# Two of four weight clips per round moved on VectorE, from the first half of an attention round to behind the output projection's evacuations

## Chip, cores and metric

The kernel runs on the 8 cores of one Trainium2 chip, the same program on each core with its own half of one batch row. The metric is the device time in microseconds (us) of the slowest core. No core waits for another.

## The reference

The layer adds two branches to its input, both fed by the same layer norm:

```python
xn = _layernorm(x)                       # x: (4, 4096, 1024) float32
x = x + attn(xn, ...) + ffn(xn, w_gate, w_up, w_down)
# attn: 16 heads, local window of 128; 4 latent heads over 64 pooled tokens; a gate mixes both; out_w
# ffn:
q_w = clip(round(w / mean|w|), -1, 1) * mean|w|          # each of w_gate, w_up, w_down
q_x = round(x * 127 / max|x|) / (127 / max|x|)           # per token
y = q( silu(q_x(xn) @ gate.T) * (q_x(xn) @ up.T) ) @ down.T
```

The point that matters here is the weight quantisation: each of the three 4096 x 1024 matrices needs the mean of its absolute values before it can be rounded and clipped to -1, 0, 1.

## The kernel before

Each core owns 2048 tokens, 16 tiles of 128. The program has three stages, with all engines meeting between them: layer norm and transposes (0 to about 165 us), attention (to about 626 us), feed-forward (to the end). The change is in the attention stage.

**Rounds.** The stage is a loop `for t in range(NT + 1)`, written out by hand for each engine; semaphores alone order the engines among each other. In round t TensorE (`pe_attn`) computes scores and values of tile t, the projections q, k, v of tile t + 2, and the gating and the output projection of tile t - 1. Each engine runs its own list strictly in order.

**VectorE in a round (`dve_attn`).** First half: the gate of tile t - 1, `row_max(t, 0)`, the latent scores, `row_max(t, 1)`, `k_copy`, clips number 2 and 3 of round t - 1 (`wd_clips(t - 1, 2, 4)`, L1113), `m1` (L1117), `pt_copy` (L968), `m2` (L1125), further copies, `row_max(t, 2)` and `(t, 3)`, `q_copy` (L914). Second half: `o_copy(0)` and `o_copy(1)` (L1032; these take the output projection, TensorE L845, out of PSUM), `pt_copy(t, 2)`, clip 0 of round t (L1173), `v_copy` (L924), `r_copy` (L1039), `pt_copy(t, 3)`, `r_copy`, clip 1 of round t (L1180), `v_copy`, `rq_copy`.

**The weights beside it.** SyncE (`sp_attn`, L625) loads eight pieces of 128 x 1024 float32 (512 KB) per round into a ring of four buffers, `slabA`. ScalarE (`piece`) either sums the absolute values of a piece (L1209) or, for the down matrix once its mean is known, rounds it to integers (L1214), after which VectorE clips it into `WD` (L1049). `SPLIT` sets how many of a round's eight pieces are of which kind: rounds 0 to 5, 13 and 15 have eight absolute sums; rounds 6 to 12 and 14 have four absolute sums and then four roundings (pieces 4 to 7), whose clips are numbered 0 to 3. ScalarE's order in a round is: exponentials, pieces 0 and 1, copies, exponentials `(t, 2)` and `(t, 3)` (L1223), pieces 2, 3 and 4, `values_copy(t, 2)` (L1234), piece 5, `values_copy(t, 3)`, pieces 6 and 7, the gate's exponential (L1248).

**Who frees a buffer.** Piece p may be loaded when piece p - 4 has been used. SyncE waits for that, in order, ahead of each load (L617 for an absolute sum, L619 for a clip):

```python
u, k = divmod(p - 4, 8)
if k < SPLIT[u][0]:
    e.wait_ge(abs_done, ABS0[u] + k + 1)
else:
    e.wait_ge(wd_clip, CNV0[u] + k - SPLIT[u][0] + 1)
```

So the clips 0 to 3 of round t - 1 free the buffers of the pieces 0 to 3 of round t. GpSimd (L1287) stores the attention output of a tile after the two `o_copy`.

**TensorE in the second half.** Output projection (L845), `p_turn(t, 2)` (L688), `v_chunk` (L641), `remote(0)` (L706), `p_turn(t, 3)`, `values(t, 2)` (L698), then `remote(1)` (L706), which waits for VectorE's first `v_copy`, `v_chunk` (L641), `values(t, 3)`, which waits for ScalarE's `values_copy(t, 2)`, the latent query chunk (L656) and the scores of round t + 1.

Of the kernel before, what the change touches and what calls it, by code (L numbers as in the profile page):

```python
# [40 lines left out]
def build_nc():  # L41
# [558 lines left out]
    def slab_ints(buf):  # L600

        return buf.bitcast(I16).rearrange(
            "p (n two) -> p n two", two=2)[:, :, 0]
# [297 lines left out]
    def dve_attn(e):  # L901
# [62 lines left out]
        def pt_copy(t, g):  # L964
            e.wait_ge(t_mm, 4 * t + g + 1)
            if 4 * t + g >= 2:
                e.wait_ge(a_mm, 4 * t + g - 1)
            e.tensor_copy(PT[:, g % 2, :, :].rearrange("p a n -> p (a n)"),  # L968
                          pb[4].bitcast(BF16)).then_inc(pt_evac, 1)
# [59 lines left out]
        def o_copy(half, k):  # L1029
            e.wait_ge(o_mm, 2 * k + half + 1)  # L1030
            sl = slice(512 * half, 512 * half + 512)
            e.tensor_tensor(out=obuf[:, k % 2, sl], in0=pb[7 - half][:, :],  # L1032
                            in1=xres[:, k % 2, sl],
                            op=Alu.add).then_inc(o_evac, 1)
# [7 lines left out]
        def wd_clips(t, k0, k1):  # L1042
            for k in range(k0, min(k1, SPLIT[t][1])):
                c = CNV0[t] + k
                p = 8 * t + SPLIT[t][0] + k

                e.wait_ge(rq_mm, c // 2 + 1)
                e.wait_ge(wd_round, c + 1)
                e.tensor_scalar(out=WD[:, c, :],  # L1049
                                in0=slab_ints(slabA[:, p % 4, :]),  # L1050
                                scalar1=1.0, scalar2=-1.0, op0=Alu.min,
                                op1=Alu.max, saturate=False
                                ).then_inc(wd_clip, 1)

        gs = 0
        for t in range(NT + 1):
# [53 lines left out]
            if nxt:  # L1110
                k_copy(pb[7], 0, t + 2)
            if prev:
                wd_clips(t - 1, 2, 4)  # L1113
                e.wait_ge(gstep, gs)
                if t >= 2:
                    e.wait_ge(mt_mm, 2 * (t - 1))
                e.tensor_tensor(  # L1117
                    out=m1[:, :].rearrange("p (h d) -> p h d", h=NH),
                    in0=AVs[:, :, 0:64], in1=ga[:, :].unsqueeze(
                        2).broadcast_to([128, NH, HD]),  # L1120
                    op=Alu.mult).then_inc(m1_done, 1)
# [42 lines left out]
            if prev:  # L1164
                k = t - 1
                e.wait_ge(xr_in[k % 2], 16 * (k // 2 + 1))
                if k >= 2:
                    e.wait_ge(o_out[k % 2], 16 * (k // 2))
                o_copy(0, k)
                o_copy(1, k)  # L1170
            if now:
                pt_copy(t, 2)
                wd_clips(t, 0, 1)  # L1173
# [391 lines left out]
    def vector_program(e):  # L1565
        dve_ln(e)
        stage_end(e, dve_done)
        stage_start(e, 1)
        dve_attn(e)
        stage_end(e, dve_done)  # L1570
        stage_start(e, 2)
        dve_ffn(e)
# [151 lines left out]
```

## Time and profile before

| | us |
|---|---|
| median of 3 runs | 1419.33 (1414.09, 1419.33, 1420.19) |
| the profiled execution | 1413.53 |
| its span on the slowest core (7), first to last instruction | 1412.0 |
| spans of the eight cores | 1387.8 to 1412.0 |
| busy in the span: TensorE, VectorE, ScalarE | 1169.6, 730.5, 617.2 |
| attention stage, starts of the first `o_copy` from round to round | 24.7 (rounds without clips), 26.3 (rounds 7 to 12) |

The profile's busy shares are averages over three stages. For this change only the attention rounds count, so the rows below are mostly from the timeline, which lists each engine's instructions in order of time with the idle time in front of each and what ended it. All rows are of core 7. The engines' short names in them: PE is TensorE, PEld its weight loads, DVE VectorE, ACT ScalarE, POOL GpSimd, SPq SyncE's issues; PEclk is TensorE's granted clock as a share of full speed. A stretch gives busy us and instruction counts per engine in the order PE, PEld, DVE, ACT, POOL.

### The profile page before, as it was taken

The numbers are of one execution on the slowest core, as the hardware profiler recorded it, in microseconds if no ns is written. First come the engines' busy times: TensorE is split into PE (matmuls) and PEld (weight loads), VectorE is DVE, ScalarE is ACT, GpSimd is POOL, SyncE is SP. The second block draws the span as 40 slices with busy tenths as digits, with TensorE's granted clock in tenths as the row PEclk, the third lists the DMA queues.
The fourth block names the chain that finished last, engine by engine and source line by source line (L and its number), as shares of the span: only waits on it lengthen the run. The fifth ranks groups of instructions, "written<-read, shape, count | busy, mean of one in ns | idle before, by whom it ended". The sixth has DMA issues, their size and how long they took to land.

```text
span 1412.0 us, 24891 instructions; the slowest of 8 cores (1387.8 to 1412.0 us)
## 1 busy us (share of the span) xinstructions
PE 1169.6 (83%) x9088; PEld 651.6 (46%) x9088; DVE 730.5 (52%) x1332; ACT 617.2 (44%) x961; POOL 119.1 (8%) x134
## 2 busy tenths in 40 slices
PE   0524689999998899723887999999999999999987
PEld 0212266767666667411333444444444444444443
DVE  4556567877888788714565333334333343333321
ACT  1648437777777667717785422122221222221300
POOL 1285000000000000000000000000000000000010
PEclk9755699999999999966898999999999999999998
DMA  9997516757666666539893011011110111100010
GB/s 208 212 219 217 167 37 184 241 178 242 190 199 210 191 195 231 176 110 318 264 292 117 0 38 33 6 38 38 38 38 0 38 38 38 38 31 1 31 60 30
DMA packets 54727, 174.13 MB, mean 123 GB/s; under 512 B 6352, under 2 KB 8656, under 8 KB 54608
## 3 DMA queue, kind: packets, MB, share of 16 engines
q1 hardware_dynamic: 43488, 145.28, 33.4%
q0 software_dynamic: 11120, 27.27, 8.0%
q8 instruction: 75, 1.23, 0.4%
q14 instruction: 44, 0.36, 0.1%
HBM read 162.03 MB, written 20.97 MB: 130 GB/s over the span
## 4 chain that ended last, share of the span: by engine, by line
PE 66%; DVE 11%; DMA 9%; ACT 6%; issue 6%; SPq 1%; DVEq 0%; ACTq 0%; POOLq 0%; POOL 0%; PEldq 0%; PEld 0%
PE psum L1505 14%; PE psum L1507 14%; PE psum L1518 8%; PE psum L1520 8%; DMA xb<-x_own 5%; PE psum L633 5%; PE psum L641 4%; PE psum L845 4%; ACT slab L1356 3%; DMA slab<-wg_l 2%; PE psum L1493 2%; PE psum L688 1%; DVE smax L960 1%; DMA xb<-x_other 1%; PE psum L706 1%
## 5 line engine op out<-in xcount | busy, mean ns | idle before, releaser
L1505 PE MATMUL psum<-WG,XQ 128*128 128x512 fp8e4 x1024 | 396.5, 387 | 56.4 <-DVE WU L1400 54.1
L1507 PE MATMUL psum<-WU,XQ 128*128 128x512 fp8e4 x1024 | 396.0, 387 | 0.0
L1366 ACT ACTIVATE sg_sb<-psum,gsc 128x512 f32<-128x512 f32 x128 | 87.3, 683 | 452.3 <-PE psum L1505 452.3
L1518 PE MATMUL psum<-WD,xh 128*128 128x512 fp8e4 x512 | 197.1, 385 | 6.4 <-DVE yb L1453 6.4
L1520 PE MATMUL psum<-WD,xh 128*128 128x512 fp8e4 x512 | 197.1, 385 | 0.0
L1423 DVE SCALAR_TENSOR_TENSOR H<-psum,usc,sg_sb 128x512 f32<-128x512 f32 x128 | 95.9, 749 | 193.8 <-ACT sg_sb L1366 193.8
L1505 PEld LDWEIGHTS psum<-WG,XQ 128*128 128x128 bf16 x1024 | 101.9, 100 | 182.3 <-issue 69.6
L1507 PEld LDWEIGHTS psum<-WU,XQ 128*128 128x128 bf16 x1024 | 101.7, 99 | 121.6 <-issue 8.7
L1412 DVE TENSOR_SCALAR xh<-psum 128x1024 bf16<-128x1024 f16 x64 | 41.3, 687 | 218.2 <-PE psum L1493 218.2
L633 PE MATMUL psum<-XN,Wqkv 128*128 128x128 bf16 x2112 | 132.2, 222 | 24.1 <-DVE lsf L1105 22.0
L633 PEld LDWEIGHTS psum<-XN,Wqkv 128*128 128x128 bf16 x2112 | 123.4, 99 | 27.8 <-issue 27.4
L1223 ACT ACTIVATE P<-psum,smax 128x256 bf16<-128x256 f32 x256 | 98.5, 483 | 31.2 <-DVE smax L960 31.2
L1209 ACT ACTIVATE slabA<-slabA 128x1024 f32<-128x1024 f32 x96 | 101.9, 1082 | 11.4 <-DMA slabA<-wu_l 4.8
L1356 ACT ACTIVATE slab<-slab,wsc 128x1024 int16<-128x1024 f32 x64 | 85.6, 1419 | 26.2 <-DMA slab<-wg_l 24.2
L1428 DVE TENSOR_REDUCE hmax<-H 128x1 f32<-128x512 f32 x128 | 87.8, 686 | 13.6 <-DVE H L1423 0.5
L1518 PEld LDWEIGHTS psum<-WD,xh 128*128 128x128 bf16 x512 | 50.8, 99 | 68.8 <-issue 10.2
L1520 PEld LDWEIGHTS psum<-WD,xh 128*128 128x128 bf16 x512 | 50.8, 99 | 61.9 <-issue 3.4
L960 DVE TENSOR_REDUCE smax<-psum 128x4 f32<-128x1024 f32 x64 | 76.6, 1218 | 2.3 <-PE psum L677 1.0
L1374 ACT ACTIVATE H<-H,sh_t 128x1024 f32<-128x1024 f32 x64 | 67.9, 1137 | 5.5 <-DVE sh_t L1444 5.5
L641 PE MATMUL psum<-Wqkv,XN 128*128 128x512 bf16 x272 | 63.9, 379 | 0.0
L845 PE MATMUL psum<-Wout,mixT 128*128 128x512 bf16 x256 | 59.9, 388 | 1.4 <-ACT mixT L1264 1.4
L1553 POOL DMA_DIRECT2D y<-yb x16 | 9.2, 572 | 598.4 <-DVE yb L1453 598.4
(161 smaller groups left out, 1384.8 us busy)
## 6 DMA issues: line engine op xcount, KB each, us to landing
slabA<-wd_l SPq DMA_DIRECT2D x64, 512.0 KB, 7.1
slabA<-wg_l SPq DMA_DIRECT2D x32, 512.0 KB, 7.8
slabA<-wu_l SPq DMA_DIRECT2D x32, 512.0 KB, 7.4
slab<-wg_l SPq DMA_DIRECT2D x32, 512.0 KB, 6.6
slab<-wu_l SPq DMA_DIRECT2D x32, 512.0 KB, 6.3
xb<-x_own SPq DMA_DIRECT2D x16, 512.0 KB, 24.2
xb<-x_other SPq DMA_DIRECT2D x16, 512.0 KB, 8.7
xres<-x_own SPq DMA_DIRECT2D x16, 512.0 KB, 9.4
```

What stands on the lines that cost most here:

```text
L633: inst = e.matmul(bank[:, 128 * oc:128 * oc + 128], Wqkv[:, kk, c0:c0 + 128], XN[:, j, kk, :], start=(kk == 0), stop=(kk == 7))
L641: inst = e.matmul(bank[:, :], XN[:, j, kk, :], Wqkv[:, kk, c0:c0 + 512], start=(kk == 0), stop=(kk == 7))
L845: inst = e.matmul(pb[7 - half][:, :], mixT[:, kk, :], Wout[:, kk, 512 * half:512 * half + 512], start=(kk == 0), stop=(kk == 7))
L960: e.tensor_reduce(out=smax[:, g % 2, :], in_=s_view(g % 2), axis=AX.XY, op=Alu.max, negate=True).then_inc(mx_done, 1)
L1209: e.activation(out=buf, in_=buf, func=AFT.Abs, accum_out=absS[:, idx:idx + 1]).then_inc(abs_done, 1)
L1223: inst = e.activation(out=P[:, g % 2, i, :].rearrange("p (b j) -> p b j", b=2), in_=s_view(g % 2)[:, i, :, :], func=AFT.Exp, bias=smax[:, ...
L1356: e.activation(out=slab_ints(buf), in_=buf, func=AFT.Copy, scale=wsc[:, 1 + (idx % 8) // 4: 2 + (idx % 8) // 4]).then_inc(slab_round, 1)
L1423: e.scalar_tensor_tensor(out=hp, in0=pb[2 + i % 2][:, :], scalar=usc[:, t:t + 1], in1=sg_sb[:, i % 2, :], op0=Alu.mult, op1=Alu.mult).then ...
L1505: gi = e.matmul(bg[:, :], XQ[:, t % 4, kk, :], WG[:, nt, kk, :], start=(kk == 0), stop=(kk == 7))
L1507: ui = e.matmul(bu[:, :], XQ[:, t % 4, kk, :], WU[:, nt, kk, :], start=(kk == 0), stop=(kk == 7))
L1518: e.matmul(pd[:, 0:512], xh[:, k % 2, kc, :], WD[:, kc, 0:512], start=(kc == 0), stop=(kc == 31))
L1520: inst = e.matmul(pd[:, 512:1024], xh[:, k % 2, kc, :], WD[:, kc, 512:1024], start=(kc == 0), stop=(kc == 31))
```

## The change

Clips 2 and 3 of round t - 1 leave their place between `k_copy` and `m1`. Clip 2 now stands between the two `o_copy`, clip 3 behind the second. Both still act on the same data and raise the same semaphore `wd_clip`, in the same order. Clips 0 and 1, SyncE's program and ScalarE's program stay as they are. Clips 2 and 3 exist for the rounds of `SPLIT` with four roundings, so the change moves instructions in the rounds t = 7 to 13 and t = 15: 16 of the 32 clips.

```diff
             if prev:
-                wd_clips(t - 1, 2, 4)
                 e.wait_ge(gstep, gs)
                 if t >= 2:
                     e.wait_ge(mt_mm, 2 * (t - 1))
...
                 o_copy(0, k)
+                wd_clips(t - 1, 2, 3)
                 o_copy(1, k)
+                wd_clips(t - 1, 3, 4)
             if now:
                 pt_copy(t, 2)
                 wd_clips(t, 0, 1)
```

## Rows read from the trace of the kernel before

**Rows 1.** The page: busy times, and two of the rows in 40 slices.
```profile
PE 1169.6 (83%) x9088; PEld 651.6 (46%) x9088; DVE 730.5 (52%) x1332; ACT 617.2 (44%) x961; POOL 119.1 (8%) x134
DVE  4556567877888788714565333334333343333321
PEclk9755699999999999966898999999999999999998
```

**Rows 2.** First halves of rounds 6, 7: length, busy by engine, clock, DMA share, GB/s.
```profile
345.87:360.41 14.54, 13.27 (x209) 11.20 (x207) 12.96 (x24) 10.83 (x28) 0.00 (x0) 1.00 0.76 246
371.16:386.90 15.74, 13.46 (x210) 11.26 (x208) 14.16 (x25) 10.78 (x27) 0.00 (x0) 1.00 0.69 219
```

**Rows 3.** Timeline of VectorE, round 8, around the clips in the first half.
```profile
402.03 1.28 DVE L1049 TENSOR_SCALAR WD<-slabA 128x1024 fp8e4<-128x1024 int16 x2
403.23 1.22 DVE L1117 TENSOR_TENSOR m<-AVs,ga 128x1024 bf16<-128x1024 f32 x1
```

**Rows 4.** SyncE's waits from 370 to 480 us, and its issues in round 8.
```profile
SPq L619 <- DVE WD L1049: 48.4, 16, 8.1
...
402.78 0.93 SPq L625 DMA_DIRECT2D slabA<-wg_l  x2
404.33 1.51 SPq L625 DMA_DIRECT2D slabA<-wd_l  x2
```

**Rows 5.** Timeline, second half of round 8: VectorE, ScalarE, GpSimd, TensorE.
```profile
413.24 0.69 DVE L1032 TENSOR_TENSOR obuf<-psum,xres 128x512 f32<-128x512 f32 x1 [0.99 <-PE psum L845]
413.33 1.10 ACT L1209 ACTIVATE slabA<-slabA 128x1024 f32<-128x1024 f32 x1
...
414.96 0.69 DVE L1032 TENSOR_TENSOR obuf<-psum,xres 128x512 f32<-128x512 f32 x1 [1.03 <-PE psum L845]
...
415.42 1.48 ACT L1214 ACTIVATE slabA<-slabA,wsc 128x1024 int16<-128x1024 f32 x1
...
416.19 0.53 POOL L1287 DMA_DIRECT2D attn_scr<-obuf  x1 [25.80 <-DVE obuf L1032]
...
417.00 0.69 DVE L1049 TENSOR_SCALAR WD<-slabA 128x1024 fp8e4<-128x1024 int16 x1 [0.74 <-ACT slabA L1214]
...
417.75 0.41 PE L698 MATMUL psum<-vext,PT 128*128 128x66 bf16 x8
...
418.43 0.59 PE L706 MATMUL psum<-RVO,lpT 128*128 128x512 bf16 x2 [0.28 <-DVE vext L924]
```

**Rows 6.** Loads (L625): four of round 8, one beside a store, all of core 7.
```profile
DMA to landing us min/median/max: 6.4/7.9/8.2
...
DMA to landing us min/median/max: 10.4/10.4/10.4
...
DMA to landing us min/median/max: 3.8/7.4/12.6
```

**Rows 7.** TensorE restarts: its gap, and stretches with the granted clock (PEclk).
```profile
612.12 0.26 PE L819 MATMUL psum<-identb,m 128*128 128x128 bf16 x1 [10.63 <-DVE m L1125]
...
612.12:618.97 6.85, 6.03 (x26) 3.05 (x27) 0.49 (x1) 1.17 (x2) 0.00 (x0) 0.50 0.00 0
...
684.87:690.65 5.78, 5.78 (x14) 2.02 (x15) 2.25 (x4) 1.94 (x2) 0.00 (x0) 0.50 0.96 311
701.40:704.30 2.90, 2.90 (x7) 1.01 (x8) 2.28 (x4) 1.97 (x2) 0.00 (x0) 0.50 0.98 308
```

**Rows 8.** Timeline, rounds 13 and 15: the first o_copy, the last pieces, the gate.
```profile
545.57 0.69 DVE L1032 TENSOR_TENSOR obuf<-psum,xres 128x512 f32<-128x512 f32 x1 [0.99 <-PE psum L845]
...
556.22 0.20 ACT L1248 ACTIVATE et<-zt 128x16 f32<-128x16 f32 x1
...
595.91 0.69 DVE L1032 TENSOR_TENSOR obuf<-psum,xres 128x512 f32<-128x512 f32 x1 [1.25 <-PE psum L845]
...
608.44 0.17 DVE L1087 TENSOR_SCALAR et<-et 128x16 f32<-128x16 f32 x1 [5.82 <-ACT et L1248]
```

**Rows 9.** The chain that ended last, end of round 15: what the gate hung on.
```profile
599.11 7.89 DMA slabA<-wu_l
```

## The prediction

> **What bounds the kernel now.** I read the page first and then went by stage, since the average says little: TensorE is busy 83% of the span, VectorE 52%, but in the attention stage, where the change is, VectorE's slices stand at 7 and 8 tenths and TensorE's granted clock at 9 (90% or more) [rows 1]. To see what the two clips cost where they are I compared two neighbouring rounds by stretches. Round 6 has no clips in its first half and takes 14.54 us from the first row maximum to the first `o_copy`; round 7 has two and takes 15.74. Their difference is 1.20, and VectorE's busy time differs by the same 1.20 [rows 2]. The timeline confirms it: from the first clip's start (402.03) to the start of `m1` (403.23) are 1.20 us, with nothing idle between [rows 3]. So VectorE bounds the first half, and the clips are on the path there.
>
> In the second half it is otherwise. VectorE stands idle 0.99 us ahead of the first `o_copy`, 1.03 ahead of the second and 0.74 ahead of clip 0: TensorE and then ScalarE bound it [rows 5]. Read only so far, the change moves two clips from a full engine into gaps.
>
> The third thing to read is who waits for a clip. SyncE spends 48.4 us in 16 waits on clips between 370 and 480 us [rows 4]. In round 8 it issues the load of piece 2 at 402.78, right behind the end of the first of the two clips, and piece 3's after the second; the loads of pieces 4 and 5, whose buffers are freed otherwise, come behind these two in SyncE's order, at 404.33 and about a us later [rows 3, 4]. These four take 6.4 to 8.2 us to land [rows 6], so the last is there at about 413.6. ScalarE takes piece 2 at 413.33 and, with piece 3 between, piece 4 at 415.42, back to back [rows 5]. The loads are hidden, piece 2 by some 4 us (402.78 + 6.4 = 409.2 against 413.33), and that cover is what the change takes away.
>
> **The change part by part.** I set s as the start of the first `o_copy` (413.24 in round 8).
>
> 1. *Removed from the first half:* 1.20 us per round, all on the path [rows 2, 3]. Eight rounds (7 to 13 and 15): -9.6 us.
>
> 2. *The clips in their new place.* `o_copy(0)` takes 0.60 from start to next start, the pitch at which clips follow each other too. Clip 2 runs from s + 0.60 to s + 1.29, inside the gap of 1.03 before `o_copy(1)` at s + 1.72 [rows 5]: free. Clip 3 delays `pt_copy(t, 2)` by 0.6, but behind that VectorE idles 0.74 for ScalarE, and TensorE's next use of it comes after `remote(0)`; nothing here, at most 0.6 if ScalarE had not been later still.
>
> 3. *The loads behind them.* SyncE now issues piece 2 at T = s + 1.35, instead of 10.5 us before s. Piece 3 waits for clip 3 (issued T + 1.7), pieces 4 and 5 are stuck behind it: T + 2.2 and T + 2.7. GpSimd's store goes out at s + 2.95 [rows 5], in the midst of them. For landing I have 6.4 to 8.2 with four loads in flight, 10.4 for one beside the store, and 3.8 as the shortest of all on this core [rows 6]. Piece 2 has the queues to itself at first: 5.5. For piece 4 I take 7.5, a little under the rows, since it stands third of four in a shorter burst but beside the store: T + 9.7.
>
> 4. *ScalarE.* It is ready for piece 2 at s + 0.1 and now waits until about s + 6.9; piece 3 follows on landing, piece 4 starts at T + 9.8 = s + 11.15 and takes 1.5 [rows 5]. VectorE's clip 0, next in its order, waits for that rounding: it starts at s + 12.7 instead of s + 3.76 (417.00 - 413.24) [rows 5]. That is +8.9. Queued behind clip 0 on VectorE are the first `v_copy`, `r_copy` and the `pt_copy`; TensorE's `remote(1)` waits for `v_copy` [rows 5], and `v_chunk`, `values(t, 3)` and the next scores stand behind that. The whole rest of the round shifts by the full +8.9. Pieces 6 and 7 are issued after pieces 2 and 3 (about s + 8 and s + 10.5) and are wanted at s + 17 and later: hidden, with a us or so to spare.
>
> 5. *TensorE's clock.* TensorE finishes `values(t, 2)` at about s + 4.9 and stands still until `v_copy` ends at s + 14: a gap of over 9 us. The nearest row is the gap of 10.63 us in the last round: the granted clock is at 0.50 (1.2 GHz) at the restart and stays there for 6.85 us; two shorter gaps in the feed-forward stage leave 5.78 and 2.90 us at 0.50 [rows 7]. Taking 4.3 us of work at half speed, 2.1 are lost, and from `remote(1)` to the next row maximum TensorE is the path. Ends: 0, if it overlaps other waits, and 3.4 (half of 6.85).
>
> A round of 7 to 12 (own clips, both effects): -1.2 + 8.9 + 2.1 = +9.8; six of them +58.8.
>
> 6. *Round 13* (eight absolute sums, no clip 0): VectorE isn't held, but ScalarE is. Piece 3 is used at s + 10.6, so piece 7 is issued at s + 10.7, lands at about s + 17.9, and the gate's exponential comes at s + 19 instead of s + 10.65 (556.22 - 545.57) [rows 8]; I allow 0.4 us of slack: +7.9 - 1.2 = +6.7.
>
> 7. *Round 15* ends in a chain that hangs on piece 7's load already: issued at 599.11, 7.89 us, then the gate, for which VectorE idles 5.82 [rows 8, 9]. It is now issued at s + 10.65 instead of s + 3.2 (+7.45), lands in 6.5, since the store is gone by then (-1.4), less the 1.2: +4.8.
>
> **Sum:** 58.8 + 6.7 + 4.8 = +70.3 on the profiled execution's 1413.5, so 1484. That execution lies 5.8 under the median of the three runs; I add half of it and predict **1487 us**.
>
> **A rule of the Trainium skill against my landing times.** The four loads of round 8 take 6.4 to 8.2 us [rows 6]. The Trainium skill (DMA: Bandwidth & Descriptors, section on the anatomy of one DMA) gives a DMA about 2.0 us fixed plus its bytes at 436 GB/s, so 3.2 us for 512 KB as an estimate, and the more for what shares the engines; by that piece 4 would land near T + 7.5 and the sum be some 13 us less. The shortest load of the trace, 3.8, comes near it; the median, 7.4, does not. Its case is held by the fast-landing rival, whose time comes from rows alone.
>
> **The rivals.**
>
> *Fast landing.* Mechanism: rounds get longer, so fewer transfers of this core and of its neighbours are in flight, and the late loads land sooner than today's. If piece 4 lands at T + 8.0 and the clock costs 1.4 (half of 2.9) a round: 6 x 2.4 = 14 less, and 2 in the two other rounds: about 1469. For it: the 3.8 in the rows. Against: four loads and a store still fall into 3 us.
>
> *Clock cost hidden.* The gap comes, but the restart's loss is not on the path: 6 x 2.1 = 12.6 less, 1474.
>
> *Slow landing.* The store and four loads share the queues as at 10.4 [rows 6]: piece 4 at T + 12.6, and the half clock lasts its 6.85: 6 x (2.9 + 1.3) = 25 more, with 2 for the other rounds: 1514.
>
> *Faster after all.* Place: ScalarE's pieces 2 to 4. If the loads did not hang on the moved clips, or were there when ScalarE comes, only term 1 would stay: 1419 - 9.6 = 1410. It decides at piece 4's start: it may slip by 1.2 us, to s + 3.4, before the round is longer than today; but its load is issued only at s + 3.5. SyncE's wait on clips and the issue right behind the clip [rows 4] speak against it.
>
> **Chances.** Forecast (1475 to 1500) 0.55; fast landing 0.17; clock hidden 0.09; slow landing 0.15; faster after all 0.02; no change that can be told 0.02. About 0.5%, 7 us, is what a measurement of this kernel can tell from no change. The range reaches from the two low cases together (1463) to the slow one (1514). Faster 0.02, same 0.02, slower 0.96.
>
> **What would show it.** In the changed kernel's rounds 7 to 12: first half near 14.5 us (step 1); SyncE's load of piece 2 at 1.35 us behind the first `o_copy` (step 3); ScalarE idle some 7 us on a DMA ahead of piece 2, and VectorE's idle ahead of clip 0 near 9 instead of 0.74 (step 4); a TensorE gap over 9 us ahead of `remote(1)`, and PEclk at half for some us after it (step 5); starts of `o_copy(0)` 36 us apart instead of 26.3; pieces 6 and 7 without idle time ahead. In round 15 the gate's exponential at s + 18. What would make it wrong: loads landing in 4 us, which takes 2 to 3 us off each round, or a second load chain, through pieces 6 and 7 or through pieces 0 and 1 of the next round, that I judged hidden and that is not.

## The result, and the profile after

The changed kernel takes 1487.81 us in the median, against 1417.55 before: a ratio of 1.0503, 95% interval 1.0463 to 1.0543. It is slower, by 70 us; 1487 was forecast, with a range of 1463 to 1514. In some executions, whatever the kernel, the cores of one die show a lower clock and the time is longer; medians count these executions, ratios and intervals leave them out. The profiled execution has a span of 1483.3 us on its slowest core, which is now core 4 (before: core 7, 1412.0).

The page of the changed kernel: busy times, the slices that answer to [rows 1], and the costliest group of pieces.

```profile
PE 1183.7 (80%) x9088; PEld 659.0 (44%) x9088; DVE 734.6 (50%) x1332; ACT 617.3 (42%) x961; POOL 119.0 (8%) x134
DVE  4467468787555655672356533333334333333421
PEclk9755799999888888897679899999999999999999
L1210 ACT ACTIVATE slabA<-slabA 128x1024 f32<-128x1024 f32 x96 | 101.6, 1074 | 77.3 <-DMA slabA<-wu_l 46.0
```

No engine has more instructions than before. TensorE is busy longer all the same: on core 4 its 9088 matmuls took 1163.8 us before and take 1183.7 now, while VectorE (733.4 and 734.6) and ScalarE (615.3 and 617.3) stay within 2 us. VectorE's slices in the attention stage fell from 7 and 8 tenths to 5 and 6, the granted clock fell from 9 tenths to 8, and ScalarE now idles 77.3 us ahead of its absolute sums, where the page of before had 11.4. Every engine waits more, and TensorE is slower as well.

The second half of round 10 on core 4, from the timeline; it answers to [rows 5] (round 8 before). The first `o_copy` starts at s = 498.54.

```profile
498.54 0.69 DVE L1032 TENSOR_TENSOR obuf<-psum,xres 128x512 f32<-128x512 f32 x1 [0.99 <-PE psum L845]
499.15 0.68 DVE L1049 TENSOR_SCALAR WD<-slabA 128x1024 fp8e4<-128x1024 int16 x1
500.27 0.69 DVE L1032 TENSOR_TENSOR obuf<-psum,xres 128x512 f32<-128x512 f32 x1 [0.43 <-PE psum L845]
500.88 0.68 DVE L1049 TENSOR_SCALAR WD<-slabA 128x1024 fp8e4<-128x1024 int16 x1
501.47 0.68 DVE L968 COPY PT<-psum 128x1024 bf16<-128x1024 bf16 x1
511.57 0.69 DVE L1049 TENSOR_SCALAR WD<-slabA 128x1024 fp8e4<-128x1024 int16 x1 [9.41 <-ACT slabA L1215]
...
504.33 1.06 ACT L1210 ACTIVATE slabA<-slabA 128x1024 f32<-128x1024 f32 x1 [5.53 <-DMA slabA<-wu_l]
...
508.73 1.06 ACT L1210 ACTIVATE slabA<-slabA 128x1024 f32<-128x1024 f32 x1 [3.25 <-DMA slabA<-wu_l]
...
510.04 1.43 ACT L1215 ACTIVATE slabA<-slabA,wsc 128x1024 int16<-128x1024 f32 x1 [0.16 <-DMA slabA<-wd_l]
...
513.01 1.01 PE L706 MATMUL psum<-RVO,lpT 128*128 128x512 bf16 x2 [9.55 <-DVE vext L924]
513.82 2.97 PE L641 MATMUL psum<-Wqkv,XN 128*128 128x512 bf16 x8
```

Read it in the order of the waits. The clips fit where they were put: the gap ahead of the second `o_copy` shrank from 1.03 to 0.43, the pitch of one clip. Then ScalarE waits 5.53 us on a DMA for piece 2 and 3.25 for piece 3; VectorE waits 9.41 for the rounding of piece 4, ahead of clip 0; TensorE waits 9.55 for the `v_copy` behind clip 0. Before, the first two waits were not there and VectorE's was 0.74.

SyncE's issues of that round, and the landings of the loads of pieces 2 and 4; they answer to [rows 4] and [rows 6].

```profile
499.91 2.05 SPq L625 DMA_DIRECT2D slabA<-wu_l  x2
502.05 8.22 SPq L625 DMA_DIRECT2D slabA<-wd_l  x4
...
DMA to landing us min/median/max: 4.3/4.3/4.3
...
DMA to landing us min/median/max: 7.9/7.9/7.9
```

The load of piece 2 goes out at s + 1.37, behind clip 2; piece 4's at 502.05, s + 3.5, and lands 7.9 us later, at 509.9, where ScalarE takes it. The Trainium skill (DMA: Bandwidth & Descriptors, the anatomy of one DMA) would give 3.2 us for 512 KB as an estimate, from a fit to transfers that GpSimd issues, while these are SyncE's: the 4.3 of the load that has the queues nearly to itself comes near it, the 7.9 beside three loads and a store does not.

Stretches of the changed kernel: the first half after the round shown, and TensorE's clock around the gap (columns as in [rows 2], core 4).

```profile
519.70:534.22 14.52, 13.43 (x211) 11.36 (x210) 12.94 (x22) 10.60 (x27) 0.00 (x0) 1.00 0.01 2
505.74:515.98 10.24, 2.97 (x8) 1.03 (x9) 3.78 (x6) 4.13 (x5) 0.00 (x0) 0.50 0.96 358
```

The first half is 14.52 us long, as in round 6 of before (14.54, [rows 2]): the gain is there. And the granted clock is at 0.50 from 505.74, inside the gap, to 515.98, 3 us behind the restart at 513.01; `v_chunk` (L641) takes 2.97 us for eight matmuls where 1.89 was its length at full clock. It had gone idle at 503.46, behind `values(t, 2)`, so the clock fell while it stood still.

**A ledger.** A ledger round runs from one first `o_copy` to the next, so it ends with the first half of the following round. From the starts of the first `o_copy`, of clip 0 and of the next round's first row maximum on all eight cores I worked out means; they carry the comparison of all runs below (us; s is the start of the first `o_copy`; "round 13" is from its first `o_copy` to round 14's).

| run | round 7 to 12 | clip 0 behind s | clip 0 to row max | row max to s | round 13 | 14 | 15 | sum, rounds 6 to 15 |
|---|---|---|---|---|---|---|---|---|
| before | 26.37 | 3.76 | 6.84 | 15.77 | 25.15 | 25.73 | 21.97 | 257.6 |
| after | 36.30 | 12.93 | 8.84 | 14.53 | 33.25 | 24.74 | 26.66 | 327.9 |
| only_clip3 | 36.21 | 12.23 | 8.85 | 15.13 | 32.78 | 25.13 | 26.07 | 327.2 |
| clips_ahead | 33.71 | 10.18 | 8.88 | 14.66 | 30.45 | 24.75 | 24.47 | 307.4 |
| clips_mid | 26.71 | 4.12 | 6.84 | 15.75 | 24.94 | 24.52 | 22.47 | 258.7 |
| load_order | 35.69 | 12.44 | 8.72 | 14.53 | 32.74 | 27.98 | 26.07 | 326.9 |
| warm_gap | 34.66 | 13.12 | 7.01 | 14.54 | 33.28 | 24.98 | 27.18 | 318.7 |
| rounded_moved | 25.14 | 3.77 | 6.84 | 14.53 | 24.94 | 24.55 | 21.61 | 247.2 |
| rounded_before | 26.36 | 3.75 | 6.84 | 15.78 | 24.85 | 25.87 | 21.69 | 257.5 |
| rounded_late | 36.19 | 12.87 | 8.78 | 14.53 | 33.32 | 24.83 | 26.54 | 327.1 |

All of the change's 70 us lies between round 6 and round 15: 327.9 - 257.6 = 70.2 (with unrounded means).

### The profile page after: what moved, and what is told of

It reads as the page before. It is cut to its first block, busy times and chain, and to the rows that moved or that the text cites. A ratio compares the mean times of both kernels' runs of the same rounds, so it can differ in the third digit from the quotient of the medians.

```text
span 1483.3 us, 24891 instructions; the slowest of 8 cores (1455.7 to 1483.3 us)
## 1 busy us (share of the span) xinstructions
PE 1183.7 (80%) x9088; PEld 659.0 (44%) x9088; DVE 734.6 (50%) x1332; ACT 617.3 (42%) x961; POOL 119.0 (8%) x134
## 3 DMA queue, kind: packets, MB, share of 16 engines
q8 instruction: 75, 1.23, 0.4%
## 4 chain that ended last, share of the span: by engine, by line
PE 63%; DMA 14%; DVE 9%; ACT 7%; issue 6%; SPq 1%; DVEq 0%; ACTq 0%; POOLq 0%; POOL 0%; PEldq 0%; PEld 0%
PE psum L1506 13%; PE psum L1508 13%; PE psum L1519 8%; PE psum L1521 8%; PE psum L633 5%; DMA xb<-x_own 4%; DMA slabA<-wd_l 4%; PE psum L845 3%; PE psum L641 3%; ACT slab L1357 3%; DMA slab<-wg_l 2%; PE psum L1494 2%; PE psum L688 1%; DMA slabA<-wu_l 1%; PE psum L656 1%
## 5 line engine op out<-in xcount | busy, mean ns | idle before, releaser
L1210 ACT ACTIVATE slabA<-slabA 128x1024 f32<-128x1024 f32 x96 | 101.6, 1074 | 77.3 <-DMA slabA<-wu_l 46.0
L641 PE MATMUL psum<-Wqkv,XN 128*128 128x512 bf16 x272 | 73.6, 421 | 0.0
L706 PE MATMUL psum<-RVO,lpT 128*128 128x512 bf16 x64 | 21.5, 422 | 60.6 <-DVE vext L924 60.1
```

The source lines that it names most:

```text
L641: inst = e.matmul(bank[:, :], XN[:, j, kk, :], Wqkv[:, kk, c0:c0 + 512], start=(kk == 0), stop=(kk == 7))
L1210: e.activation(out=buf, in_=buf, func=AFT.Abs, accum_out=absS[:, idx:idx + 1]).then_inc(abs_done, 1)
```

## The experiments

My theory: the clips' new place costs nothing by itself; what costs is that the loads of pieces 2 to 5 leave late, ScalarE waits for them, and VectorE and TensorE wait for ScalarE, with a restart at half clock on top. The rivals are named with each run.

**One clip alone.** Clip 2 back in the first half, clip 3 moved.

```diff
             if prev:
+                wd_clips(t - 1, 2, 3)
                 e.wait_ge(gstep, gs)
...
                 o_copy(0, k)
-                wd_clips(t - 1, 2, 3)
                 o_copy(1, k)
                 wd_clips(t - 1, 3, 4)
```

> One part alone: clip 2 stays in the first half, only clip 3 moves behind the second o_copy. My theory (what costs is the issue time of the load that is queued last, pieces 4 and 5 stand behind clip 3 in SyncE's order): piece 2 is hidden again, but pieces 3, 4 and 5 are issued 3 us behind the first o_copy as in the full change, so clip 0 still starts some 12 us behind it, +8.3 against before; less 0.6 in the first half, and 1.3 for the clock: +9 per round, +66 in all, 1483 us. Rival (each moved clip carries half of the cost): +35, 1452 us.

Measured 1484.55 us, ratio 1.0482 (1.0457 to 1.0507). One clip does as much harm as two: clip 0 at 12.23 against 12.93. It is not the clips' work but the place of the last one in SyncE's order. The timeline of round 9 (core 0, s = 464.27) has piece 2 without a wait, piece 3 with a long one, and VectorE waiting for the rounding behind both:

```profile
464.37 1.11 ACT L1210 ACTIVATE slabA<-slabA 128x1024 f32<-128x1024 f32 x1
...
472.50 1.06 ACT L1210 ACTIVATE slabA<-slabA 128x1024 f32<-128x1024 f32 x1 [6.93 <-DMA slabA<-wg_l]
...
476.25 0.69 DVE L1049 TENSOR_SCALAR WD<-slabA 128x1024 fp8e4<-128x1024 int16 x1 [8.37 <-ACT slabA L1215]
```

**The place of the clips, in two steps.** In `clips_mid` both stand behind `pt_copy(t, 1)`, in `clips_ahead` directly ahead of the first `o_copy`; their old place is empty in both.

```diff
                 pt_copy(t, 1)
+                if prev:                          # clips_mid
+                    wd_clips(t - 1, 2, 4)
...
             if prev:
+                wd_clips(t - 1, 2, 4)             # clips_ahead
                 k = t - 1
```

> Both clips move to behind pt_copy(t, 1), 5.3 us ahead of the first o_copy and still on VectorE's path. My theory: nothing is saved in the first half; the loads are issued 4.7 to 3.1 us ahead of the first o_copy, piece 4 lands some 4.2 us behind it, clip 0 starts at 5.8 instead of 3.76, TensorE's gap is too short for the clock to fall: +2 per round of 7 to 12, +2 and +1 in rounds 13 and 15, +15 in all, 1432 us. Rival (moving the clips is what costs, not how late the loads are): near the full change, above 1470. Rival (the loads have enough cover): no change, 1417.

Measured 1418.01 us, ratio 1.0035 (1.0005 to 1.0066), not the 1432 forecast: the number is that of the rival "the loads have enough cover" (1417), and the ledger is only 1.0 us above the kernel before. The rival "moving is what costs" is out, but my figures were off. I had put the clips 5.3 us ahead of s; they stand 6.5 ahead, since all the work behind them moves up. So the loads leave a us earlier than I had reckoned, the piece 4 load lands at s + 2.5, and ScalarE waits 0.18 for it in round 9:

```profile
445.92 1.44 ACT L1215 ACTIVATE slabA<-slabA,wsc 128x1024 int16<-128x1024 f32 x1 [0.18 <-DMA slabA<-wd_l]
...
447.46 0.69 DVE L1049 TENSOR_SCALAR WD<-slabA 128x1024 fp8e4<-128x1024 int16 x1 [1.14 <-ACT slabA L1215]
```

Clip 0 slips by 0.37 on the mean, the stretch from clip 0 to the row maximum keeps its 6.84, so nothing is lost to the clock, and the cover that before had is used up almost exactly.

> Both clips move directly ahead of the first o_copy, into the 0.99 us gap there. My theory: first half -1.2 +0.2; loads issued from 0.25 us ahead of the first o_copy, piece 4 lands 8.3 behind it, clip 0 at 9.9 instead of 3.76; the clock still falls (1.3): +6.4 per round of 7 to 12, +5 and +3 in rounds 13 and 15, +46 in all, 1463 us: cost in proportion to the delay of the loads. Rival (a fixed cost once the cover is gone): as the full change, 1488.

Measured 1463.22 us, ratio 1.0334 (1.0299 to 1.0369): as forecast. Clip 0 at 10.18; in round 9 of core 0 (s = 453.33) VectorE waits for it so:

```profile
464.12 0.69 DVE L1049 TENSOR_SCALAR WD<-slabA 128x1024 fp8e4<-128x1024 int16 x1 [7.90 <-ACT slabA L1214]
```

The four places together, by the issue of piece 4's load, which stands behind both clips: 8.9 us ahead of s (before), 4.8 ahead (`clips_mid`), 0.6 behind (`clips_ahead`) and 3.5 behind (the full change) give clip 0 at 3.8, 4.1, 10.2 and 12.9. The first 4.1 us cost almost nothing, since they are cover; the next 5.3 cost 6.1 and the last 2.9 cost 2.7, about a us per us.

**SyncE's order.** The full change, loads in another order.

```diff
-            for p in range(8 * t, 8 * t + 8):
+            for p in [8 * t + i for i in (0, 1, 4, 5, 2, 3, 6, 7)]:
```

> The full change, but SyncE loads the pieces of a round in the order 0, 1, 4, 5, 2, 3, 6, 7, so that pieces 4 and 5 no longer stand behind the waits for the moved clips. My theory (ScalarE must still use pieces 2 and 3 first, and these land some 9 us behind the first o_copy): clip 0 at 11.7 instead of 13.0, -1.3 per round of 7 to 12, 1480 us. Rival (SyncE's order is the main cause): clip 0 is back near 4 and the time near 1425.

Measured 1490.19 us, ratio 1.0519 (1.0491 to 1.0547): a miss, no gain. The main point holds: with pieces 4 and 5 landed long before, clip 0 is still at 12.44, since ScalarE takes pieces 2 and 3 first:

```profile
478.68 1.06 ACT L1210 ACTIVATE slabA<-slabA 128x1024 f32<-128x1024 f32 x1 [4.78 <-DMA slabA<-wg_l]
...
483.28 1.06 ACT L1210 ACTIVATE slabA<-slabA 128x1024 f32<-128x1024 f32 x1 [3.45 <-DMA slabA<-wg_l]
```

The new order gave 0.6 us in each of rounds 7 to 12 (3.6 in all) and took 3.2 in round 14, where the loads of pieces 2 and 3, which wait for no moved clip there, now stand behind the ones that wait for ScalarE's pieces 0 and 1. There ScalarE now waits for piece 2 (core 6), where in the full change it takes it at once:

```profile
654.04 1.06 ACT L1210 ACTIVATE slabA<-slabA 128x1024 f32<-128x1024 f32 x1 [2.31 <-DMA slabA<-wu_l]
```

A wait that is lifted from one load is put on another.

**The clock.** The full change, with matmuls that nobody reads in TensorE's gap.

```diff
                 values(t, 2)
+                if 7 <= t <= 12:
+                    for i in range(38):
+                        e.matmul(pb[0][:, :], identb[:, :],
+                                 Wout[:, i % 8, 0:512], start=True, stop=True)
```

> The full change with 38 matmuls of 512 columns, whose result nobody reads, in TensorE's gap behind values(t, 2) of rounds 7 to 12 (8.2 us of a gap of 9.5). My theory (the clock falls in the gap and the restart runs at half speed on the path): the granted clock stays at 1.00 through rounds 7 to 12, clip 0 to the next row maximum takes 6.8 us instead of 8.1 to 8.9, -1.3 to -2.1 per round, 1475 to 1480 us. Rival (the clock's loss is hidden): no change against 1488.

Measured 1480.36 us, ratio 1.0429 (1.0393 to 1.0464). That interval just touches the full change's (from 1.0463), so the totals alone would be thin; the ledger, 318.7 against 327.9, is clearer. From clip 0 to the next row maximum the mean is 7.01 instead of 8.84, and `v_chunk` behind the gap is back to 1.89 us (round 10, core 0):

```profile
494.65 8.36 PE L873 MATMUL psum<-Wout,identb 128*128 128x512 bf16 x38
504.62 0.59 PE L706 MATMUL psum<-RVO,lpT 128*128 128x512 bf16 x2 [1.60 <-DVE vext L929]
505.22 1.89 PE L641 MATMUL psum<-Wqkv,XN 128*128 128x512 bf16 x8
...
384.00:628.00 244.00, 219.54 (x2438) 145.22 (x2437) 150.81 (x279) 131.27 (x259) 3.72 (x7) 0.98 0.48 161
```

The last line is the stretch of rounds 7 to 13 as a whole: its granted clock is 0.98. In the full change (rounds 7 to 12, 387 to 608 us, core 4) it is 0.86. So 1.8 us per round of the change's cost is the half clock behind the gap. The Trainium skill (TensorE: Matmul & The Clock Gate, section on what is actually happening) says that full clock is something activity earns and idling loses; the trace agrees, and the matmuls that fill the gap need not be useful ones.

**The loads set free.** One tile more; ScalarE writes the rounded pieces 6 and 7 there, and the next round's loads of pieces 2 and 3 wait for the rounding.

```diff
+    rnd = NEXT("rnd", [128, 2, 1024], I16)
...
+                    elif k >= 6:                                   # sp_attn
+                        e.wait_ge(wd_round, CNV0[u] + k - SPLIT[u][0] + 1)
...
+                if k >= 6:                                         # act_attn, piece
+                    out = rnd[:, k - 6, :]
+                    if CNV0[t] >= 4:
+                        e.wait_ge(wd_clip, CNV0[t] - 4 + k - 3)
...
-                                in0=slab_ints(slabA[:, p % 4, :]), # wd_clips
+                                in0=(rnd[:, k - 2, :] if k >= 2 else
+                                     slab_ints(slabA[:, p % 4, :])),
```

> The full change, but ScalarE writes pieces 6 and 7, rounded, into a tile of their own (2 x 128x1024 int16), and the loads of pieces 2 and 3 of the next round wait for this rounding instead of for the moved clips. My theory (the clips' new place is free in itself, and only the lost cover of the loads costs): ScalarE's and TensorE's long gaps are gone, only the gain of the first half stays, 8 x 1.2 = 9.6: 1408 us. Rival (the new place costs by itself, as the clips delay o_copy and pt_copy): 1417 or more.

Measured 1406.89 us, ratio 0.9920 (0.9897 to 0.9943) to before: 0.8% faster than the kernel before, a small step but outside its interval, and the ledger gives 10.4 us (257.6 against 247.2). Timeline of round 9 on core 4, s = 435.18:

```profile
435.27 1.11 ACT L1214 ACTIVATE slabA<-slabA 128x1024 f32<-128x1024 f32 x1
435.79 0.68 DVE L1052 TENSOR_SCALAR WD<-rnd 128x1024 fp8e4<-128x1024 int16 x1
...
436.91 0.69 DVE L1035 TENSOR_TENSOR obuf<-psum,xres 128x512 f32<-128x512 f32 x1 [0.43 <-PE psum L848]
...
437.51 0.68 DVE L1052 TENSOR_SCALAR WD<-rnd 128x1024 fp8e4<-128x1024 int16 x1
...
438.94 0.69 DVE L1052 TENSOR_SCALAR WD<-slabA 128x1024 fp8e4<-128x1024 int16 x1
```

The clips sit in the same gap as in the full change. SyncE issues the load of piece 2 at 419.6, 15.6 us ahead of s, instead of 1.37 behind it; ScalarE takes piece 2 without a wait, and clip 0 starts at s + 3.76, where it stood before. The rounds are 26.37 - 25.14 = 1.23 us shorter. SyncE's waits from 370 to 480 us (total, times, longest) shrink as well. The first line is the full change, which waits for clips alone; the other two are `rounded_moved`, which waits for a clip or for a rounding into the new tile:

```profile
SPq L619 <- DVE WD L1049: 78.0, 12, 20.8
...
SPq L622 <- DVE WD L1052: 15.8, 8, 2.7
SPq L620 <- ACT rnd L1224: 9.4, 9, 1.5
```

The control, with the same tile and the clips where they were before:

> The control: the clips where they were before, with the tile of their own for rounded pieces 6 and 7. My theory (before, the loads are covered, so freeing their buffers earlier brings nothing): as before, 1417 us. If it is faster, the loads held something before that I did not see, or a clip that reads packed int16 is shorter than 0.69 us.

Measured 1415.11 us, ratio 0.9992 (0.9975 to 1.0009). Freeing the buffers earlier is worth nothing as long as the loads are covered; the gain of `rounded_moved` is the moved clips'.

**One wait put back.** `rounded_moved` without its two lines in `sp_attn`; no instruction of a compute engine differs, only the semaphore that SyncE waits for ahead of two loads a round.

> As rounded_moved, with one wait put back: the loads of pieces 2 and 3 of the next round again wait for the moved clips, though their buffers are free since the rounding. Clips, tiles and every instruction of the compute engines are those of rounded_moved; only the time at which SyncE may issue differs. My theory (the lateness of the loads alone is the cost): back to the full change, 1488 us, rounds 7 to 12 at 36.3 us against 25.1. Rival (part of the full change's cost came from clips and loads sharing a buffer, or from the form in which ScalarE writes): clearly less, under 1470.

Measured 1493.64 us, ratio 1.0559 (1.0511 to 1.0606), rounds 7 to 12 at 36.19: the full change again (its median lies 6 us higher than that of the full change, while the ledgers, 327.1 and 327.9, agree within 1 us). ScalarE's waits in round 9 (core 0) are those of the full change:

```profile
468.30 1.06 ACT L1212 ACTIVATE slabA<-slabA 128x1024 f32<-128x1024 f32 x1 [5.25 <-DMA slabA<-wg_l]
...
472.31 1.06 ACT L1212 ACTIVATE slabA<-slabA 128x1024 f32<-128x1024 f32 x1 [2.86 <-DMA slabA<-wg_l]
```

Which semaphore SyncE waits for, ahead of two loads a round, is worth some 87 us by the medians and 80 by the ledger (327.1 - 247.2). This is the pair that settles the cause.

## Why the prediction was right, and where it wasn't

1. *First half, -1.20 per round:* 15.77 - 14.53 = 1.24.
2. *The clips in their new place, nothing:* right; the second `o_copy` stays 1.73 behind the first, and `rounded_moved` shows the place free of cost.
3. *The loads:* issue at s + 1.35 was forecast, s + 1.37 measured. Landing was mixed: piece 2 in 4.3 where I took 5.5 (round 10), piece 4 in 7.9 where I took 7.5. Piece 3 landed in 7.0, at 508.6, only 1.3 ahead of piece 4; step 4 has no number for it ("follows on landing").
4. *ScalarE, then VectorE, +8.9:* clip 0 at 12.93 against 3.76, +9.17. I had one long wait ahead of piece 2, until s + 6.9; there are two, 5.53 and 3.25, and 0.16 ahead of piece 4. Over all cores and rounds 7 to 12 I read means of 5.68, 2.55 and 0.59 ahead of pieces 2, 3 and 4. So the step failed in its detail: piece 4's landing, by which I reckoned, is late by only 0.59 more than piece 3 and its absolute sum are, and `load_order`, which took that wait away altogether, gained only 12.93 - 12.44 = 0.49. The time of the rounding came out all the same, because the two paths to it are nearly equally long.
5. *The clock, +2.1:* 8.84 - 6.84 = 2.00, and `warm_gap` gives 1.83 of it back. That the loss is on the path, which I had argued from who feeds the row maximum, is shown.

A round of 7 to 12: +9.8 forecast, +9.93 measured.

6. *Round 13:* the size was right, the mechanism was not. (The -1.2 of my term falls into other rows of the ledger: round 14 has no moved clips in its first half.) I had +7.9 by the chain piece 3, load of piece 7, gate's exponential. Measured +8.10 (33.25 - 25.15), but the exponential isn't what VectorE waits for. On all eight cores the gate (L1087) follows the row maximum with at most 0.09 us between, and the row maximum has waited for TensorE's scores (L677). What binds is the other branch, which I had not followed to its end: `values_copy(13, 2)` late, TensorE idle 6.77 us for it, then at half clock through the latent chunk and the scores, so that the row maximum itself starts late.

```profile
622.54 0.60 PE L698 MATMUL psum<-vext,PT 128*128 128x66 bf16 x8 [6.77 <-ACT AVs L1235]
622.95 1.90 PE L656 MATMUL psum<-XN,Wrq 128*128 128x128 bf16 x16
...
627.51 0.20 ACT L1249 ACTIVATE et<-zt 128x16 f32<-128x16 f32 x1
...
627.90 1.23 DVE L960 TENSOR_REDUCE smax<-psum 128x4 f32<-128x1024 f32 x1 [1.38 <-PE psum L677]
629.04 0.17 DVE L1087 TENSOR_SCALAR et<-et 128x16 f32<-128x16 f32 x1
```

The exponential came at s + 18.96 (s = 608.55), where I had 19: a right number for an event that was not last, as it was over 1.3 us before the gate came up on VectorE. On core 7 the two branches meet within 0.1 us, so there the chain that I had is level with the other.

7. *Round 15:* 6.0 was forecast for the round itself, 4.69 measured (26.66 - 21.97). The term that was off is the landing of piece 7: issued at s + 10.9, as forecast, it lands in 4.3 us and not in 6.5. ScalarE is then still busy with pieces 4 to 6, one behind the other, and the gate's exponential comes at s + 16.3 on core 4 (683.34 - 667.00) instead of s + 18.

The sum, +70.3, stands against 327.9 - 257.6, +70.2. The misses, +0.8 over rounds 7 to 12 and -1.3 in round 15, went against each other: that it fits to a tenth is luck. Two sums of the rivals are off by a us or so: fast landing comes to 1471 and not 1469 (1487 - 14.4 - 2), the two low cases together to 1462 and not 1463.

Of the rivals, "fast landing", "slow landing" and "clock cost hidden" did not come about; single rounds lean to either side (35.0 us in rounds 7 and 8 of core 5, 38.7 in round 7 of core 6), and I did not follow up why. "Faster after all" is what `rounded_moved` is: it needed the loads not to hang on the moved clips.

By the prediction's working, the estimate of 3.2 us would have put the time some 13 us too low; the landing times in the rows of this trace carried the sum.

## What to carry to other kernels

An instruction that frees a buffer is also the start of the next load into it: before moving it into an idle gap, ask who waits for its semaphore, what stands behind that wait in the issuing queue, and how many us of cover the load has. Where the cover is smaller than the move, cut the tie first (here 4 KB per partition for rounded data), and the gap is free to take. When several branches are late, follow each to the instruction where they meet: in round 13 the branch that I followed arrived second.

## What was not expected of the hardware

ScalarE's rounding takes less time when it writes the int16 result packed into another tile than when it writes it to every second place of its own float32 input; VectorE's clip takes almost the same time from either. The two lines of `rounded_moved`, each with its two forms (duration ns min/median/max):

```profile
L1224 ACT ACTIVATE slabA<-slabA,wsc x16: 1436/1462/1492, 361.8 to 565.8; 128x1024 int16<-128x1024 f32 x16
L1224 ACT ACTIVATE rnd<-slabA,wsc x16: 1133/1144/1152, 367.9 to 570.0; 128x1024 int16<-128x1024 f32 x16
...
L1052 DVE TENSOR_SCALAR WD<-slabA x16: 693/694/695, 363.4 to 567.4; 128x1024 fp8e4<-128x1024 int16 x16
L1052 DVE TENSOR_SCALAR WD<-rnd x16: 681/683/684, 385.5 to 587.6; 128x1024 fp8e4<-128x1024 int16 x16
```

0.32 us less per piece on ScalarE, 0.01 on VectorE. Whether the packed form or the writing back into its own input makes the difference was not tried. It changed no time here: `rounded_before` has it too.
